# Value sums of attention in groups of eight heads, with twelve places for exponentials, and cross-attention's masks made earlier

### What does this kernel compute?

```python
# self-attention: q, k, v = split(layernorm(x) @ w_qkv.T + b_qkv), 16 heads of 16
q, k = rope(elu(q) + 1), rope(elu(k) + 1)
attn = softmax(q @ k.T / sqrt(16)); x = x + attn @ v + conv3(v) + b_lepe
# cross-attention (memory = the context, query = layernorm(x))
k_mem, v_mem = split(memory); logits = q @ k_mem.T + b
logits = logits + MASK_VALUE * (1 - (arange(256) < seq_len))
x = x + softmax(logits) @ v_mem
# then x = x + moe(layernorm(x))
```

### What does the change do?

`ex` gets 12 places of a head each, not 8; head h of item i takes place (16 i + h) mod 12. The value sums of the first and second four heads of each half of an item stand together, at the step where the second four stood. An exponential waits for one group of four further back. The masks are made at step -31.

```diff
+EXS = 3 * G
-        ex = asb("ex", [P, 2 * G, T * N])
+        ex = asb("ex", [P, EXS, T * N])
-        MASKS = -4
+        MASKS_MADE, MASKS = -31, -4
                 def sum_values(i, q, tt):
...
-                                        ex[:, h % (2 * G), tt * N:(tt + 1) * N], start=(tt == 0), stop=(tt == T - 1))
+                                        ex[:, (H * i + h) % EXS, tt * N:(tt + 1) * N], start=(tt == 0), stop=(tt == T - 1))
-                    for q in range(QUARTETS):
-                        for tt in range(T):
-                            if (i := at(n, SUM + G * q + 1, 0, ITEMS)) is not None:
-                                sum_values(i, q, tt)
+                    for q in range(1, QUARTETS, 2):
+                        if (i := at(n, SUM + G * q + 1, 0, ITEMS)) is not None:
+                            for k in (q - 1, q):
+                                for tt in range(T):
+                                    sum_values(i, k, tt)
                 def again(i, h):
                     eng.wait_ge(rescored, H * i + h + 1)
-                    reach(eng, summed, QUARTETS * i + h // G - 1)
+                    reach(eng, summed, QUARTETS * i + h // G - 2)
...
-                    a.activation(ex[:, h % (2 * G), :], bank[2 + h % 2][:], ACT.Exp, scale=float(D) ** -0.5)\
+                    a.activation(ex[:, (H * i + h) % EXS, :], bank[2 + h % 2][:], ACT.Exp, scale=float(D) ** -0.5)\
                 for n in range(-LEAD, END):
-                    if n == MASKS:
+                    if n == MASKS_MADE:
                         masks()
```

### What did one profiled run look like?

The page is one execution under the profiler, slowest core; times in us unless marked ns, Lnnn a source line. Parts: engine busy times, 40 slices in busy tenths (PEclk is TensorE's granted clock), DMA queues, the critical chain, the costliest instruction groups (busy, mean ns, idle before and its releaser), DMA issues. The chain is left out here.

```text
span 1660.3 us, 33557 instructions
## 1 busy us (share of the span) xinstructions
PE 1523.3 (92%) x11794; PEld 1255.6 (76%) x11794; DVE 851.0 (51%) x1935; ACT 727.7 (44%) x1469; POOL 891.7 (54%) x1191
## 2 busy tenths in 40 slices
PE   4799999998977889879999399999999999999996
PEld 2466666655544555458888399999999999999996
DVE  4799999987987999953443111222221122221111
ACT  3488888787966888743332011111111111111111
POOL 5666666632365777657777524444444444444443
PEclk9899999999988999979999799999999999999998
DMA  6434333457586766213210357777777777777774
GB/s 197 127 111 117 112 114 114 116 156 221 171 154 165 178 184 181 75 56 83 51 51 14 97 166 241 257 256 261 261 262 255 220 255 261 261 261 256 252 226 132
DMA packets 107985, 287.66 MB, mean 173 GB/s; under 512 B 28356, under 2 KB 84868, under 8 KB 93412
## 3 DMA queue, kind: packets, MB, share of 16 engines
q1 hardware_dynamic: 81252, 262.51, 48.4%
q0 software_dynamic: 26624, 23.76, 8.5%
HBM read 234.90 MB, written 49.82 MB: 171 GB/s over the span
## 5 line engine op out<-in xcount | busy, mean ns | idle before, releaser
L1498 DVE TENSOR_TENSOR gTe<-bank,sge 128x480 f32<-128x480 f32 x128 | 84.2, 658 | 581.9 <-ACT sge L1474 581.9
L1386 POOL DMA_INDIRECT out<-yse,idx x128 | 184.4, 1441 | 366.5 <-DVE yse L1489 328.5
L1026 DVE TENSOR_REDUCE nm<-bank 128x2 f32<-128x512 f32 x512 | 344.8, 684 | 44.2 <-PE bank L599 42.4
L825 ACT ACTIVATE ex<-bank 128x512 f32<-128x512 f32 x512 | 300.2, 593 | 82.7 <-PE bank L641 81.3
L1474 ACT ACTIVATE sge<-bank 128x480 f32<-128x480 f32 x128 | 73.0, 570 | 394.7 <-PE bank L1429 394.7
L1429 PE MATMUL bank<-xgT,ew 128*128 128x160 f32 x1536 | 226.9, 306 | 7.4 <-DMA ew<-in_ew 6.3
L599 PE MATMUL bank<-kT,qT 99*128 99x256 bf16 x1024 | 201.1, 278 | 30.3 <-DVE nm L1026 27.6
L1429 PEld LDWEIGHTS bank<-xgT,ew 128*128 128x128 f32 x1536 | 217.1, 195 | 11.2 <-issue 8.8
L1429 PE MATMUL bank<-xgT,arena 128*128 128x160 f32 x1536 | 219.5, 299 | 1.8 <-DMA arena<-in_ew 1.8
L641 PE MATMUL bank<-qT,kT 102*128 102x256 bf16 x1024 | 199.5, 277 | 21.7 <-DMA qT<-nmT 13.2
L1429 PEld LDWEIGHTS bank<-xgT,arena 128*128 128x128 f32 x1536 | 211.2, 190 | 2.3 <-issue 2.3
(11 more groups left out here) (165 smaller groups left out, 2172.4 us busy)
## 6 DMA issues: line engine op xcount, KB each, us to landing
ew<-in_ew SPq DMA_DIRECT2D x32, 2304.0 KB, 8.4
arena<-in_ew SPq DMA_DIRECT2D x32, 2304.0 KB, 8.3
stk<-stg SPq DMA_DIRECT2D x96, 256.0 KB, 2.2
qT<-stk SPq DMA_DIRECT2D x96, 256.0 KB
kT<-stk SPq DMA_DIRECT2D x96, 256.0 KB
cx<-in_ctx SPq DMA_DIRECT2D x16, 512.0 KB
rows<-row SPq DMA_DIRECT2D x16, 320.0 KB
xt_dram<-xnT SPq DMA_DIRECT2D x16, 256.0 KB
```

Source lines behind the costliest of these rows:

```text
L825: a.activation(ex[:, h % (2 * G), :], bank[2 + h % 2][:], ACT.Exp, scale=float(D) ** -0.5)\
L1026: v.tensor_reduce(nm[:, :, h], bank[h % 2][:].rearrange("p (t n) -> p t n", t=T), AX, ALU.max, negate=True).then_inc(max_found, 1)
L1386: pl.indirect_dma_start(out=y, out_offset=bass.IndirectOffsetOnAxis(ap=idx[k][:, c:c + 1].bitcast(U32), axis=0), in_=yse[par][:, c, :], in ...
```

### How fast was the old version?

| | |
|---|---|
| median of 3 runs | 1657.71 us (1656.52 to 1659.51) |
| profiled execution's own time | 1662.01 us |
| its span | 1660.3 us |
| busy PE, PEld | 1523.3 us (92%), 1255.6 us (76%) |
| busy DVE, ACT, POOL | 851.0 us (51%), 727.7 us (44%), 891.7 us (54%) |
| mean granted TensorE clock | 0.967 |

### Did it help?

New time over old: 1.0162, so slower.

| | before | after |
|---|---|---|
| median | 1657.56 us (4 runs) | 1684.99 us (4 runs, 1679.86 to 1688.40) |
| ratio | | 1.0162, 95% interval 1.0131 to 1.0192 |
| span of the profiled execution | 1660.3 us | 1681.1 us |
| mean granted TensorE clock in it | 0.967 | 0.959 |

The change makes the kernel slower by 27 us, where 12 us less were forecast. The traces show where the time goes.

The account below looks back on a forecast made before the run. TensorE and VectorE were taken to bound the attention stages together. From 1657.7 us, 8.5 (self-attention), 1.5 (cross-attention) and 2.2 us (masks) were subtracted, giving 1645.5 us, range 1634 to 1656 us.

Parts of the forecast that it names:

- Changing to the narrow tiles and back: Value sums on TensorE, both attention stages: 0.62 us per group; 64 groups instead of 128 take about 39.7 us off its queue.
- Half of 16.8 us of idle VectorE in self-attention: Self-attention, about 310 us long: half of VectorE's 16.8 us idle time is won, 8.5 us.
- Cross-attention is VectorE's already; I take 1.5 us.: Cross-attention, VectorE busy 96.72 of 100 us late in it: little can reach the end, 1.5 us gained.
- The prediction's strongest rival: Half of 64 double groups leave VectorE idle 0.7 us more: 22 us lost, about 1668 us; slower given 0.08.
- 12 us of gains: Whole kernel: the gains in self-attention, cross-attention and from the masks, kept in the rival's sum 1657.7 + 22 - 12.
- The early masks: Masks move into VectorE's 7.59 us gap before 22.45 us; the remainder starts earlier, 2.2 us gained.

### Why was the prediction wrong?

Forecast were 1645.5 us, 12 us less; measured were 1684.99 us, 27 us more (ratio 1.0162, 1.0131 to 1.0192).

**The main cause.** The change joins pairs of groups of value sums into double groups. A double group keeps TensorE from making scores for 2.07 us, where a single group took 1.21 us. VectorE takes the row maxima of one head in 0.68 us from two score banks, and so has at most 1.4 us of that work waiting, often half. Behind the double group at 375.20 us it idles 1.11 us, where it idled 0.24 us in the kernel before. ScalarE copies the sums twice per item, 64 times in all. From the 25th copy, where self-attention's projections have ended, to the last, the changed kernel took 25.3 us longer over 39 double groups, and in that time VectorE waited 49.8 us for scores instead of 26.3 us. With groups of four put back and all else of the change kept, the kernel took 0.9977 of the time before (0.9961 to 0.9993), so the grouping is the whole loss. With groups of eight in self-attention alone it took 1.0016 (0.9997 to 1.0036): the double groups of cross-attention bring 1.5%, those of self-attention 0.4%.

**Two parts of the loss.** In 19 of the 39 stretches from one copy of sums to the next the granted clock was full (1.00 of 2.4 GHz) in both kernels, and they lost 9.8 us, up to 1.06 us each. The other 20 lost 15.6 us, and the clock was below full in one kernel or in both. Leaving out half of each sum makes a double group as long as one group of four was and leaves it as late. In the full-clock stretches eights then lost only 2.2 us to fours (12 stretches), against 8.6 us with whole sums (20 stretches), so at the full clock the length is most of what costs. But the medians of these two kernels are still 1.1% apart (1657.02 and 1639.46 us), with granted clocks of 0.9485 and 0.9595. So the lower clock came with the grouping even when the groups were short, and why it did stays open.

**Changing to the narrow tiles and back was to cost 0.62 us per group.** Half wrong. Joining two groups saved 0.35 us (2.42 us became 2.07 us). The Trainium skill, "TensorEngine Tiling (Array Packing)", Key Properties, says that changing the tiling mode drains TensorE; this trace agrees that a change costs something, 0.35 us here. The other 0.27 us of idle weight port behind a group were matmuls of that group still running: a second group's loads then go at the pace of the matmuls, and the whole group's loads took 1.45 us, not 1.18.

**Half of 16.8 us of idle VectorE in self-attention was to be won, 8.5 us.** This term was mis-sized, and had the wrong sign for the stage as a whole. In the even part an item took 20.93 us instead of 21.05 us, so 0.12 us per item, 1.25 us from the first copy of sums to the 25th. Shorter stretches for one pair of groups (9.87 for 10.30 us) were given back in the other (11.06 for 10.75 us), where VectorE waited 0.97 us for scores behind the double group. The last four items, with no projections left beside them, lost 7.0 us.

**"Cross-attention is VectorE's already; I take 1.5 us."** This is the step that failed. That TensorE has slack on average was right: VectorE was busy 96.72 of 100 us late in the stage. I concluded that joining groups is harmless there. But slack on average does not cover a stretch without scores longer than what the two banks hold; VectorE fell to 90.56 of 100 us. In place of 1.5 us won, the copies of sums from the first of cross-attention to the last took 17.5 us longer, part of it at the lower clock.

**The prediction's strongest rival, double groups that cost 22 us.** It named the mechanism, double groups that let VectorE run dry, and gave 1668 us; slower had a chance of 0.08. It charged 22 us, half of the double groups with 0.7 us each, near the 25.3 us that the trace lost over 39 of them. It was still 17 us short, mostly because it kept 12 us of gains, of which only 2.13 us had shown by the 25th copy. It also had no term for the clock, so the near size of the 22 us is in part luck.

**The early masks were to give 2.2 us.** They went where they were forecast, between 14.73 and 17.0 us, at no cost to the first projection (22.49 us against 22.45). Where they had stood, the turn on TensorE that needs the rotated tile and the remainder began 2.39 us after the rotated tile's end before (49.18 against 46.79 us), and 0.05 us after it in the changed kernel (48.67 against 48.62 us), so this step was right at its place. What of it reaches the end wasn't measured alone. Masks and places together, with groups of four, gave a ratio of 0.9977 (0.9961 to 0.9993), about 4 us with an interval from 1 to 6 us; 2.2 us is compatible with that, no more.

**Two explanations that fell.** ScalarE's wait ahead of its copies of the sums grew from 15.1 to 75.1 us, which looked like the cause. With the copy moved behind the exponential of its step the kernel took 1.0188 (1.0154 to 1.0222): nothing came back. The other is that 32 records without a break do the harm and one head between them is enough to cure it. With one head put between the two groups the kernel took 1.0127 (1.0097 to 1.0157). One head is 0.69 us of VectorE's work in 1.54 us of TensorE's, and VectorE still idled 0.96 + 0.85 us, which may be why; no run shows it.

**The clock's share.** The changed kernel's four executions had clocks of 0.957 to 0.963, the profiled one before had 0.967. At the 1.4 us per 0.001 that its own runs show (1688.40 us at 0.957, 1679.86 us at 0.963) the 0.0085 between the median and 0.967 would be about 12 of the 27 us; that is an estimate. Another 13 executions of the kernel before give nearly the same rate: 1658.59 us at 0.966 and 1649.78 us at 0.973, 1.3 us per 0.001. These windows of 10 us show the clock, first before, then after (columns: length, busy us and counts of PE, PEld, DVE, ACT, POOL, then clock, DMA share, GB/s):

```profile
610.00:620.00 10.00, 7.97 (x83) 4.23 (x84) 9.86 (x29) 8.33 (x18) 8.71 (x15) 1.00 0.48 149
620.00:630.00 10.00, 9.89 (x108) 6.79 (x108) 9.86 (x30) 9.04 (x20) 6.30 (x13) 1.00 0.83 214
630.00:640.00 10.00, 7.66 (x77) 4.05 (x77) 9.83 (x32) 7.89 (x15) 8.59 (x13) 1.00 0.49 162
```

```profile
610.00:620.00 10.00, 8.39 (x79) 5.13 (x78) 8.19 (x23) 6.99 (x14) 5.80 (x9) 0.83 0.45 128
620.00:630.00 10.00, 8.70 (x89) 5.83 (x87) 9.86 (x33) 7.93 (x19) 7.67 (x13) 1.00 0.72 215
630.00:640.00 10.00, 7.75 (x72) 4.56 (x73) 8.34 (x24) 7.03 (x14) 6.59 (x11) 0.83 0.42 114
```

The windows hold the same times and not quite the same work. Before, they were at 2.4 GHz throughout; after, part of every second one was at 1.2 GHz. The Trainium skill, "TensorE: Matmul & The Clock Gate", Part 1, says that the gate's ratio is set by how busy TensorE has been recently; the rows agree only as far as that TensorE was busy 25.5 of the 30 us before and 24.8 us after. No run here held the clock fixed, so whether the lower clock follows from idle time of TensorE or from something else of the grouping stays open. The loss of 0.86 us in each stretch between 366 and 385 us stands without it: there the clock was full in both kernels.

### What carries over to other kernels?

Before joining work of the engine that feeds others into longer stretches, compare the stretch with what the fed engine has ready in its buffers, in us: here 2.07 us against at most two maxima of 0.68 us. An engine with slack on average can still not be held that long, and here the loss was largest where the fed engine sets the pace. Idle time of a port behind a group is a price of switching only as far as the group's own matmuls have ended by then. And look at the clock of every run, not of the profiled one alone: the profiled run with half sums was the fastest of ten, and by itself it would have hidden most of a difference of 1.1%.

### What did the runs show of the hardware?

- From the end of the weight load before to the next scores' load, value sums with 32-column weights took 2.07 us for 32 records and 1.21 us for 16: 0.86 us per further 16 records, 54 ns each, and 0.35 us for the change to this kind and back.
- In the run with groups of eight in self-attention alone, one double group took 3.46 us of matmuls at a mean granted clock of 0.57 (342 to 346 us), against 1.93 us at 1.00, and VectorE waited 3.20 us behind it.
- The same program's time followed its mean granted clock from run to run, by about 1.4 us per 0.001 (1643.78 us at 0.960, 1660.88 us at 0.948), measured with half of each sum left out, so differences under 1% in this kernel need several runs and a look at the clock.
- The turn of the maxima (24 columns) costs 0.21 us of idle weight port as the sums (32 columns) do. Where the sums came right behind it, in the kernel with one head between the groups, they had no such idle time of their own (timeline):

```profile
374.23 0.10 PEld L614 LDWEIGHTS bank<-identb,nms 128*24 128x24 bf16 x2 [0.21 <-issue]
...
374.24 0.65 PEld L657 LDWEIGHTS bank<-ex,va 128*32 128x32 f32 x16
```
